# Second cross attention of a Perceiver kernel: ten of sixteen heads turned by GpSimd and DMA, keys turned two tiles a transfer

**Profile.** How to read it: one execution, slowest core, us unless ns; L and a number is a source line. 1 busy time by engine, 2 the same in 40 slices (tenths; PEclk the granted TensorE clock), 3 DMA queues, 4 the chain that set the end, 5 groups by cost and what they waited for, 6 DMA issues and landing times.

```text
span 1912.1 us, 48723 instructions
## 1 busy us (share of the span) xinstructions
PE 1632.2 (85%) x17765; PEld 1136.6 (59%) x17765; DVE 1387.3 (73%) x2857; ACT 1154.2 (60%) x2365; POOL 442.4 (23%) x353
## 2 busy tenths in 40 slices
PE   4888888888888647966999999999999999985798
PEld 2555555555555436843666666666666666664688
DVE  4888888998889743044888888888888888884100
ACT  2777777777777611213767677677677676771222
POOL 2777766777766500000000000000000000000000
PEclk9999999999999766977999999999999999996799
DMA  5565555565554423703433433333334333230376
GB/s 165 129 141 137 134 134 125 138 143 135 139 136 106 98 88 151 242 0 75 81 84 72 77 74 80 86 71 73 80 74 91 71 69 80 55 106 22 129 268 222
DMA packets 508954, 209.34 MB, mean 109 GB/s; under 512 B 465418, under 2 KB 496612, under 8 KB 508644
## 3 DMA queue, kind: packets, MB, share of 16 engines
q1 hardware_dynamic: 508900, 208.61, 43.9%
HBM read 92.83 MB, written 0.13 MB: 49 GB/s over the span
## 4 chain that ended last, share of the span: by engine, by line
PE 52%; DVE 17%; issue 16%; DMA 8%; ACT 4%; POOL 2%; DVEq 1%; SPq 1%; ACTq 0%; POOLq 0%
PE ps_ring L1282 9%; PE ps_s L1332 8%; PE ps_o L1362 8%; PE ps_o L1282 5%; PE ps_s L1239 4%; PE ps_ring L1233 4%; DVE probsT L823 3%; PE ps_o L1233 3%; DMA wout<-in_L_ffn_W_dram 3%; PE ps_o L1465 3%; DMA win<-vals 2%; DVE blkmax L858 2%; DVE vals L823 2%; DVE den L872 2%; PE ps_ring L1270 1%
## 5 line engine op out<-in xcount | busy, mean ns | idle before, releaser
L1282 PE MATMUL ps_ring<-w,ctxT 128*128 128x256 f16 (+1 forms) x1512 | 290.5, 329 | 2.2 <-DVE vals L823 1.4
L858 DVE TENSOR_REDUCE blkmax<-ps_s 128x1 f32<-128x896 f32 x224 | 243.3, 1086 | 38.9 <-PE ps_s L1332 34.4
L823 DVE SCALAR_TENSOR_TENSOR probsT<-ps_ring,probsT 128x384 f16<-128x384 f32 (+1 forms) x406 | 241.6, 609 | 23.3 <-ACT probsT L663 23.2
L855 DVE CUSTOM_DVE_ANT_0 masked_s<-ps_s,mask_add,negprev 128x896 f32<-128x896 f32 x224 | 256.6, 1146 | 0.0
L663 ACT ACTIVATE probsT<-ps_ring 128x384 f16<-128x384 f32 (+1 forms) x406 | 210.8, 537 | 46.7 <-PE ps_ring L1233 45.7
L701 ACT ACTIVATE probs<-ps_s,negcur 128x896 f32<-128x896 f32 x224 | 226.8, 1013 | 8.4 <-DVE negcur L860 8.3
L663 ACT ACTIVATE vals<-ps_ring 128x256 f16<-128x256 f32 (+1 forms) x252 | 121.4, 487 | 158.8 <-PE ps_ring L1282 119.5
L1362 PE MATMUL ps_o<-probsT,vals 128*64 128x128 f16 (+1 forms) x7840 | 208.2, 221 | 9.2 <-DMA probsT<-win 6.3
L1362 PEld LDWEIGHTS ps_o<-probsT,vals 128*64 128x64 f16 (+1 forms) x7840 | 180.7, 105 | 39.0 <-issue 39.0
L1282 PEld LDWEIGHTS ps_ring<-w,ctxT 128*128 128x128 f16 x1512 | 141.6, 98 | 99.0 <-DVE vals L823 2.1
L823 DVE SCALAR_TENSOR_TENSOR vals<-ps_ring,vals 128x256 f16<-128x256 f32 (+1 forms) x252 | 137.5, 554 | 58.3 <-ACT vals L663 54.4
(11 more groups left out here) (317 smaller groups left out, 2811.8 us busy)
## 6 DMA issues: line engine op xcount, KB each, us to landing
ctx_nat<-in_ctx_dram SPq DMA_DIRECT2D x28, 896.0 KB, 4.6
win<-in_L_ffn_W_dram SPq DMA_DIRECT2D x16, 1024.0 KB, 4.9
wout<-in_L_ffn_W_dram SPq DMA_DIRECT2D x16, 1024.0 KB, 7.2
win<-in_L_ffn_W_in_dram SPq DMA_DIRECT2D x8, 1024.0 KB, 5.0
wout<-in_L_ffn_W_out_dram SPq DMA_DIRECT2D x8, 1024.0 KB, 7.3
mask_raw<-in_mask_Bx1xSxS_ik_dram SPq DMA_DIRECT2D x14, 448.0 KB, 3.4
vals<-in_L_xattn_Wkv_dram SPq DMA_DIRECT2D x1, 2048.0 KB, 11.2
probsT<-win SPq DMA_TRANSPOSE x112, 3.5
```

What stands on the lines that cost most here:

```text
L823: dve.scalar_tensor_tensor(out=dst, in0=src, scalar=scale, in1=lead, op0=ALU.mult, op1=ALU.subtract).then_inc(L.ring_free[bank], 1)
L855: dve.tensor_tensor_reduce(masked_s[:, n, :], s, mask_add[:, :], 1.0, negprev[:, h:h + 1], ALU.add, ALU.min, negcur[:, h:h + 1]).then_inc( ...
L858: dve.tensor_reduce(blkmax[:, h:h + 1], s, AX.X, ALU.max).then_inc(L.blkmax, 1)
L1282: ins = pe.matmul(dst, ctxT[:, x, c, t * P:(t + 1) * P], w16[:, c, y, half * w:(half + 1) * w], start=i == 0, stop=i == len(passes) - 1 an ...
```

**Timings so far.**

- median of 3 runs: 1909.38 us (1905.83 to 1915.31)
- profiled execution, its own time: 1913.85 us
- its span in the trace: 1912.1 us
- PE busy: 1632.2 us (85%)
- DVE busy: 1387.3 us (73%)
- ACT busy: 1154.2 us (60%)
- POOL busy: 442.4 us (23%)
- granted TensorE clock, mean: 0.949

**Task.**

```python
x = x + _L0_xattn_ref(_layernorm(x), ctx, ctx, mask, ...)     # 16 heads of 16, masked
x = x + _L0_attn_ref(_layernorm(x), ...)
x = x + _L0_ffn_ref(_layernorm(x), ...)
x = x + _L1_xattn_ref(_layernorm(x), ctx, ...)                # the change acts here
x = x + _L1_attn_ref(_layernorm(x), ...)
x = x + _L1_ffn_ref(_layernorm(x), ...)

def _L1_xattn_ref(x, memories, ln_g, ln_b, Wq, Wkv, Wm, Wo, bo):   # memories = ctx
    q = _split_heads((layernorm(x) * ln_g + ln_b) @ Wq)        # 16 x 128 x 64
    mem = _split_heads(memories @ Wm)                         # 16 x 12544 x 64, keys and values
    k = concatenate([k of x, mem]); v = concatenate([v of x, mem])
    dots = einsum('bhid,bhjd->bhij', q, k) * scale
    attn = softmax(dots)
    return einsum('bhij,bhjd->bhid', attn, v) @ Wo + bo
```

**Patch.** L1 now takes the way of L0 for the same ten heads (0 to 4 and 8 to 12): GpSimd splits their probabilities into two fp16 parts, and one DMA of 14 tiles of 128 x 128 turns each; their transposes on TensorE and their evictions on ScalarE and VectorE are gone from L1, and the products with the values are done in other periods (`weighted_at`: two heads at h % 8 = 6, 0, 1 and 2). L0 and L1 share the semaphores of that way (`way`, with `blocks_sent` as the offset of the counts). The tiles of the natural groups of L1 are projected in periods 2 to 5 of each half (2, 2, 2 and 1 tiles; before 1, 2, 1, 2 and 1 in periods 2 to 6), and their keys are turned by one DMA for two tiles (four per half instead of seven). For this the values and keys of L1 lie by halves of the heads in `vals`, and `kT_half` has the tile as its outer dimension. SyncE's order in a half is: keys of tiles 0-1, head 0, keys 2-3, head 1, keys 4-5, keys 6, heads 2, 3 and 4.

```diff
--- before.py
+++ after.py
@@ -37,7 +37,7 @@
 
 
 
-    def __init__(self, name, head_dim, feature_cols, masked, crossbar, sent, sem):
+    def __init__(self, name, head_dim, feature_cols, masked, crossbar, sent, way, sem):
         self.name = name
         self.dv = head_dim
         self.cols = feature_cols
@@ -66,12 +66,9 @@
         self.ring_free = [sem(f"{name}_ring_free{i}") for i in range(3)]
         self.high = sem(name + "_high")
         self.scores = sem(name + "_scores")
-        self.asked = sem(name + "_asked") if crossbar or sent else None
-        self.lead = sem(name + "_lead") if sent else None
-        self.split = sem(name + "_split") if sent else None
-        self.sent_in = [sem(f"{name}_sent_in{i}") for i in range(5 if sent else 0)]
+        self.lead, self.split, self.sent_in, self.blocks_sent = way
         self.keys_in = sem(name + "_keys_in") if crossbar else None
-        self.blkmax = sem(name + "_blkmax")
+        self.blkmax = None if masked else sem(name + "_blkmax")
         self.negmax = sem(name + "_negmax")
         self.probs = sem(name + "_probs")
 
@@ -94,7 +91,8 @@
 
     def natural_at(self, h):
 
-        tiles = {2: (0,), 3: (1, 2), 4: (3,), 5: (4, 5), 6: (6,)}
+        tiles = {2: (0, 1), 3: (2, 3), 4: (4, 5), 5: (6,)} if self.crossbar else \
+            {2: (0,), 3: (1, 2), 4: (3,), 5: (4, 5), 6: (6,)}
         return (1 if h < HEADS // 2 else 0), tiles.get(h % (HEADS // 2), ())
 
     def context_at(self, h):
@@ -160,7 +158,7 @@
 
         if h < 0:
             return self.sent_at(b - 1, h + HEADS)
-        return b * len(self.sent) + sum(1 for x in self.sent if x <= h)
+        return b * len(self.sent) + (self.blocks_sent * len(self.sent) + sum(1 for x in self.sent if x <= h))
 
     def weighted_by(self, b, h):
 
@@ -315,10 +313,12 @@
         ps_s16 = ps_s[:, :].bitcast(FP16)
 
         RING = (ps_ring[:, 0:512], ps_ring[:, 512:1024], ps_o[:, 512:1024])
-        L0 = Cross("x0", 16, 512, True, False, (0, 1, 2, 3, 4, 8, 9, 10, 11, 12), sem)
-        L1 = Cross("x1", 64, 1024, False, True, (), sem)
+        sent = (0, 1, 2, 3, 4, 8, 9, 10, 11, 12)
+        way = (sem("pair_lead"), sem("pair_split"), [sem(f"pair_turned{i}") for i in range(5)])
+        L0 = Cross("x0", 16, 512, True, False, sent, (*way, 0), sem)
+        L1 = Cross("x1", 64, 1024, False, True, sent, (*way, NBLK), sem)
         kT_half = [w[:, :, :, :].rearrange("p a b c -> p (a b c)").bitcast(FP16)[:, 0:8 * BLK]
-                   .rearrange("p (h k) -> p h k", h=8) for w in (win, wout)]
+                   .rearrange("p (t h k) -> p t h k", t=TILES, h=8) for w in (win, wout)]
 
         flat16 = lambda w: w.rearrange("p a b c -> p (a b c)").bitcast(FP16)
         pairs0 = [flat16(win[:, :, :, :])[:, i * 2 * BLK:(i + 1) * 2 * BLK] for i in range(4)] \
@@ -349,13 +349,23 @@
             v = vals[:, t * per:(t + 1) * per].rearrange("p (h part d) -> p h part d", part=2, d=L.dv)
             return v[:, heads, part, :]
 
+        def half_of_keys(L, half, tiles):
+
+            first = (half * TILES + tiles[0]) * L.cols
+            return vals[:, first:first + len(tiles) * L.cols]
+
         def natural_group(L, half, t, part):
+            if L is L1:
+                return half_of_keys(L, half, (t,)).rearrange("p (h part d) -> p h part d", part=2, d=L.dv)[:, :, part, :]
             units = L.cols // L.dv // 2
             return natural(L, t, slice(half * units, (half + 1) * units), part)
 
         def stationary(L, t, head, parts):
 
-            unit = head // 8 * 16 + 8 + head % 8 if L is L0 else head
+            if L is L1:
+                at = head % 8 * 2 * L.dv
+                return half_of_keys(L, head // 8, (t,))[:, at + parts.start * L.dv:at + parts.stop * L.dv]
+            unit = head // 8 * 16 + 8 + head % 8
             at = t * 2 * L.cols + unit * 2 * L.dv
             return vals[:, at + parts.start * L.dv:at + parts.stop * L.dv]
         mask_in = sem("mask_in")
@@ -372,6 +382,7 @@
         dve_step = sem("dve_step")
         pool_step = sem("pool_step")
         pool_asked = sem("pool_asked")
+        sp_asked = sem("sp_asked")
 
         def chunked(w):
             return w.rearrange("(c p) n -> p c n", p=P)
@@ -456,34 +467,33 @@
 
             def transpose_keys(L, half, tiles, place):
 
-                for t in tiles:
-                    bank, seq = place(("natural", half, t))
+                for g in L.last_in_banks([("natural", half, t) for t in tiles]):
+                    bank, seq = place(g)
                     sp.wait_ge(L.ring_free[bank], seq)
-                    sp.sem_inc(L.asked, 1)
-                    at = t * 2 * L.cols + half * L.cols
-                    sp.dma_start_transpose(kT_half[half][:, :, t * P:(t + 1) * P],
-                                           vals[:, at:at + L.cols]).then_inc(L.keys_in, 16)
+                    sp.sem_inc(sp_asked, 1)
+                sp.dma_start_transpose(
+                    kT_half[half][:, tiles[0]:tiles[-1] + 1, :, :].rearrange("p t h k -> p (t h) k"),
+                    half_of_keys(L, half, tiles)).then_inc(L.keys_in, 16)
 
             def transpose_probs(L, b, h, kind):
 
                 sp.wait_ge(L.split, L.sent_at(b, h))
-                sp.sem_inc(L.asked, 1)
+                sp.sem_inc(sp_asked, 1)
                 if h >= 8 or kind != "first":
                     sp.wait_ge(L.pv, L.weighted_by(b, h - 8))
-                    sp.sem_inc(L.asked, 1)
+                    sp.sem_inc(sp_asked, 1)
                 sp.dma_start_transpose(probsT[:, h % 8, :, :].rearrange("p a (t q) -> p (a t) q", q=P),
                                        halves_of(L, h)).then_inc(L.sent_in[L.sent.index(h) % 5], 16)
 
             def stream_half(L, b, half, kind, with_keys):
 
-                for h in range(half * 8 + 2, half * 8 + 8):
+                for h in range(half * 8 + 2, half * 8 + 6):
                     if with_keys:
                         transpose_keys(L, 1 - half, L.natural_at(h)[1], lambda g: L.at(b, g))
-                    if h - 2 in L.sent:
+                    if L.masked or h % 8 in (2, 3):
                         transpose_probs(L, b, h - 2, kind)
-                for h in range(half * 8 + 6, half * 8 + 8):
-                    if h in L.sent:
-                        transpose_probs(L, b, h, kind)
+                for h in range(half * 8 + (4 if L.masked else 2), half * 8 + 5):
+                    transpose_probs(L, b, h, kind)
 
             def stream_block(L, b, kind):
 
@@ -503,7 +513,8 @@
                 sp.wait_ge(L.ring_full[bank], seq)
                 ctx_load(L, 1)
                 if L.crossbar:
-                    transpose_keys(L, 0, range(TILES), L.at_first)
+                    for h in range(10, 14):
+                        transpose_keys(L, 0, L.natural_at(h)[1], L.at_first)
                 stream_block(L, 0, "first")
                 with sp.Fori(0, NBLK - 3) as i:
                     stream_block(L, i + 1, "body")
@@ -611,7 +622,7 @@
                 hi, lo = halves_of(L, h)[:, 0:BLK], halves_of(L, h)[:, BLK:2 * BLK]
                 place = L.sent.index(h)
                 if kind != "first" or place >= 5:
-                    pool.wait_ge(L.sent_in[place % 5], (b * 2 + (place >= 5)) * 16)
+                    pool.wait_ge(L.sent_in[place % 5], (b * 2 + (2 * L.blocks_sent + (place >= 5))) * 16)
                     pool.sem_inc(pool_asked, 1)
                 pool.wait_ge(L.probs, b * HEADS + (h + 1))
                 pool.sem_inc(pool_asked, 1)
@@ -1314,7 +1325,7 @@
                 x = h // L.heads_per_turn
                 if L.crossbar:
                     if h % 8 == 0:
-                        pe.wait_ge(L.keys_in, 16 * TILES * (b * 2 + (h // 8 + 1)))
+                        pe.wait_ge(L.keys_in, 16 * 4 * (b * 2 + (h // 8 + 1)))
                 elif h >= 2:
                     if h % L.heads_per_turn == 0:
                         out_of_ring(L, [L.at(b, ("keys", x))])
@@ -1326,11 +1337,11 @@
                 if h >= 2 or kind != "first":
                     pe.wait_ge(L.negmax if L.masked else L.probs, b * HEADS + (h - 1))
                 passes = 1 if L is L0 else 2
-                k = kT_half[h // 8][:, h % 8, :] if L.crossbar else kT[:, x % 4, :]
                 for t0, t1 in RANGES:
                     for i in range(passes):
                         ins = pe.matmul(ps_s[:, 1024 * n + t0 * P:1024 * n + t1 * P], q16[:, h, i, :],
-                                        k[:, t0 * P:t1 * P], start=i == 0, stop=i == passes - 1)
+                                        kT_half[h // 8][:, t0:t1, h % 8, :] if L.crossbar
+                                        else kT[:, x % 4, t0 * P:t1 * P], start=i == 0, stop=i == passes - 1)
                 ins.then_inc(L.scores, 1)
 
             def weighted(L, b, h, g):
@@ -1345,7 +1356,7 @@
                 for x in heads:
                     if x % HEADS in L.sent:
```

(2 more changed lines are left out.)

**After the run.** The edit cost 2.7% of the run time.

The changed kernel takes 1961.78 us (median of 4 runs, 1961.4 to 1964.06) against 1912.14 us (median of 4 runs, one more than above): 1.0266 times the time before, 95% interval 1.0235 to 1.0297. The forecast was 1838 us; it moved the other way.

A forecast was written before the change was run, and what follows sets the result against it. TensorE was taken to bound L1: a block of 59.4 us less 7.7 and 3.0, plus 6 of new waits, gives 55; fourteen blocks give 63 us off, and with some lateness perhaps hidden 1838 us, range 1775 to 1895.

The forecast's parts named there:

- a wait for keys: L1, TensorE's chain: about 3.0 us once a block, to go with the keys produced a period earlier.
- Removed work: L1, TensorE: the fp32 transposes of ten heads, 0.44 + 0.33 us each, take 7.7 us off a block.
- The bare block of 48.7 us: L1: a block of 59.4 us less 7.7 of transposes and 3.0 of waiting for keys, if nothing new appeared.
- GpSimd's work: L1: GpSimd's time a head as in L0, at most 337 us for 110 heads, was said to fit.
- 6 us of new waits a block: L1, TensorE: heads 1, 2 and 3 land late behind the keys, 3 us a half, 6 a block.
- 1.65 us for a head's transfer: DMA: price of one head's transfer, from L0's 24.9 us of DMA a block less 8.4 for context and mask.
- the queue was reckoned in bytes: L1, one DMA queue: 16.4 us of keys, 16.5 of heads and 5.6 of context sum to 38.5 us a block.
- the clock: L1, TensorE: busy 57.4 of 59.4 us a block, at full clock.
- The way to the other side: L1: eighteen non-overlapping transfers of 3.0 to 3.5 us bind a block by DMA at 61 to 62; 1940 us; slower 0.07.

**Why the prediction was wrong.**

The change sends ten heads of the second cross attention (L1) through GpSimd and transposing DMAs beside the keys; L1 walks the context in 14 blocks, each in two halves of eight heads. The forecast was 1838 us, 55 us a block: 59.4 as before, less 7.7 for the transposes and 3.0 for a wait for keys (the bare block, 48.7), plus 6 of new waits. A block took 62.7 us and the kernel 1962.

The main cause of the loss: in each half five heads and all keys go through one ordered DMA queue. From the first key transfer to the landing of head 3 it takes 19.9 us, TensorE has less to do in that time, and its waits also bring its clock down. Without any key transfer behind the first block the changed kernel took 1843 us instead of 1962: the key transfers in the heads' queue cost 118 us, and everything else in the change gains 66 against 1910 us.

Two terms of the sum failed, the bare block by 4.9 us and the new waits by 3.0.

- **Removed work: right.** 7.7 us of transposes a block was the estimate; with no key transfers TensorE is busy 49.8 us a block where the kernel before was busy 57.4, so 7.6 us.
- **The bare block of 48.7 us, before any new wait: wrong, the larger miss.** With heads sent and no key transfers at all a block took 53.6 us. Some 2 us of the miss are a misreading that the profile before could have shown: 3.0 us is the time from a key transfer's issue to its landing, of which TensorE stood idle 1.0 us a block, so that 48.7 us lay below TensorE's own work (57.4 - 7.7 = 49.7 us). Nearly all of the other 2.9 us are waits put at nothing: 1.7 us a block for ScalarE's exponentials, where there was none, and 1.1 more for VectorE. The keys' new periods and transfers alone, without the heads, already made the kernel 22 us slower, with the wait for keys gone and new ones for VectorE in its place. And GpSimd's work was checked for its own length only; VectorE's tiny update of the running maximum, for which the exponentials wait, went from 159 to a mean of 643 ns beside it. All 70 of these updates that started during a subtraction of GpSimd's ended 12 to 18 ns after it, up to 1667 ns long; those beside an idle GpSimd took 159 to 161. The Trainium skill, "SBUF — State Buffer", section "Who interferes with whom", says that a VectorE instruction with two inputs from SBUF contends with a GpSimd instruction that reads SBUF. It says that the port pair the two share is an exclusive lock. This trace agrees with both. How much of these waits the lock makes, and how much the bunched projections, wasn't tried by itself.
- **6 us of new waits a block for heads that land late: right in kind, too small.** The forecast had head 1 late by 1.8 us and heads 2 and 3 by 1 to 2 in each half, and late they were: TensorE waited 7.4 us a block for heads 1 and 3, most of it (5.2) for head 1. With what the waits took in clock, the key transfers cost 9.0 us a block (62.7 against 53.6).
- **Why too small, first: 1.65 us for a head's transfer.** It came from L0, the first cross attention. In L1 it takes 2.15 us, since its source doesn't begin at a multiple of 512 bytes. With 96 bytes of small tensors moved, so that most sources do, most transfers ran at 272 to 292 GB/s instead of some 213 and the kernel took 1899 us, 63 less; the kernel before gained nothing by the same move.
- **Second: the queue was reckoned in bytes alone.** At the forecast's prices the seven tiles of keys and four heads up to head 3 are 7 x 1.17 + 4 x 1.65 = 14.8 us; they took 19.9. A transfer also holds the queue for 1.1 us when it carries one square of 128 x 128, and the queue waits for tiles not yet made while heads that are ready stand behind. With nearly all bytes of the keys gone a block still took 59.8 us; with the transfers gone as well, 53.6. Of the 9.0 us a block, 2.9 are thus the keys' bytes and 6.1 their place and issue time in the queue.
- **Third: the clock.** The forecast kept it at full. It was 0.93 on average, 0.50 behind a wait of 2.5 us, and TensorE's same matmuls took 53.4 us a block instead of 49.8. These 3.6 us are part of the 9.0.
- **The way to the other side** was a block bound by DMA at 61 to 62 us, by transfers that don't overlap, and 1940 us; it had 7 in 100 for any slowdown. The block came out at 62.7, and DMA stood behind it, but its number was met in part by luck: the transfers do overlap, and the eight landed at 2.5 us each, not 3.0 to 3.5. The DMA engines were busy 0.75 of the time, not all of it: the queue stands still between the last head of a half and the first keys of the next, and runs without a pause where TensorE waits for it.

What stays open: whether another order in SyncE's queue, or fewer heads, turns the change into a gain; and what is left to win once GpSimd's subtractions are kept away from VectorE's updates.

**What to carry to other kernels.**

When work moves to an asynchronous path, lay out the whole ordered queue as a timeline, each entry with when its input is ready, its issue time, its bytes and its landing, and hold it against what the waiting engine has to do meanwhile; a busy share of 0.75 says nothing of this. Take a transfer's time from one with the same source, and look where in the partition that begins. A piece of the chain from a transfer's issue to its landing is not idle time of the engine that needs it: take off only what that engine stood still. A stage in which TensorE comes to wait for microseconds can also pay in clock, and an engine that gets work for the first time (GpSimd here) is to be checked for what it does to its neighbour's smallest instructions.

**What the runs showed of the hardware.**

- The rate of a transposing DMA from SBUF to SBUF goes with where its source begins in the partition: 272 to 293 GB/s at a multiple of 512 bytes, about 200 to 230 GB/s at 96 or 384 bytes off one, and landings no earlier at 64 (4.4 us against 4.5; offset 256 not tried). The destination doesn't matter: `probsT` itself was 96 bytes off in L0, with 290 GB/s. The Trainium skill, "DMA: Bandwidth & Descriptors", section "Constraints" of the X-bar transpose, asks for 32 bytes; all of these meet that, and the measured rates still differ by about a third.
- Issuing a transpose held SyncE's queue 1.1 us for one square, 1.23 for 8 and 1.4 to 2.9 for 14 or 16.
- TensorE's granted clock was 0.50 right behind an idle stretch of 2.5 us, and 1.00 again some microseconds later; behind one of 1.8 us, in the run with one square a key transfer, the next product and scores kept their 1.36 and 0.93 us.
- A VectorE instruction of one element a partition, with two inputs in SBUF, took up to 1.67 us when it started during a subtraction of GpSimd's, and ended with it; beside an idle GpSimd it took 0.16.
